# Splitting the attention maxima into bf16 rows after the transpose instead of before it

### What is the reference?

```python
q = _apply_rope(proj(wq, bq), cos, sin)      # (B, 16, 512, 8); k likewise
att = jnp.einsum('bhtd,bhsd->bhts', q, k) * (1.0 / np.sqrt(D))
att = jnp.where(causal[None, None], att, NEG_BIG)
att = jax.nn.softmax(att, axis=-1)
y = jnp.einsum('bhts,bhsd->bhtd', att, v)
...
x = _layernorm(x + attention(x))
x = _layernorm(x + mx_linear(x))
```

### What was edited?

Before, VectorE wrote the high part and the rest of the 128x16 maxima as 128x32 bf16, and TensorE turned both in one bf16 matmul. Now TensorE transposes the f32 maxima themselves to 16x128 in PSUM, ScalarE's copy rounds them to the high row tile, and VectorE subtracts that from PSUM into a second row tile. The two tiles are sent with one transfer for each half and part, four in place of two. VectorE's subtraction stands behind slots (0,5), (1,5), (2,6) and (3,5), and at the start behind the fourth maximum of group 1.

```diff
--- before.py
+++ after.py
@@ -99,8 +99,7 @@
         val = [sb(f"val{i}", [P, NT, H, VW]) for i in range(2)]
 
         negmax = sb("negmax", [P, 2, 2, 2, NT])
-        negmax_part = sb("negmax_part", [P, 2, 2, 2, 2, NT], BF16)
-        maxrow = sb("maxrow", [32, 2, P], BF16)
+        maxrow = [sb(f"maxrow_{n}", [16, 2, P], BF16) for n in ("hi", "mid")]
         prob = [sb(f"prob{i}", [P, SLOTS, T]) for i in range(2)]
         ones_bf = prob[0][0:2 * NP, 0, 0:T // 2].bitcast(BF16)
         y_raw = sb("y_raw", [P, 2, T])
@@ -165,7 +164,6 @@
         max_full = sem("max_full")
         max_done = sem("max_done")
         max_hi_done = sem("max_hi_done")
-        max_split = sem("max_split")
         exp_full = sem("exp_full")
         exp_done = sem("exp_done")
         masked = sem("masked")
@@ -226,7 +224,8 @@
         ACT_AT = {"q_swap": (0, 5), "k_swap": (1, 7), "y_back": (1, 1), "q_hi": (1, 2), "q_mid": (1, 6), "k_hi": (2, 4), "k_mid": (2, 9),
                   "xd": (3, 8), "norm1": [(2, 0), (2, 1), (2, 2), (2, 3)],
                   "norm2": [(0, 8), (0, 9), (1, 0), (1, 2)]}
-        DVE_AT = {"stats2": (0, 2), "moments2": (0, 4), "q_cos": (0, 6), "shift2": (0, 8),
+        DVE_AT = {"max_mid": [(0, 5), (1, 5), (2, 6), (3, 5)],
+                  "stats2": (0, 2), "moments2": (0, 4), "q_cos": (0, 6), "shift2": (0, 8),
                   "stats1": (1, 6), "moments1": (1, 7), "k_cos": (1, 8), "shift1": (2, 0),
                   "block_scales": (2, 4), "binades": (2, 6), "magic": (2, 7), "lower": (3, 4)}
         POOL_AT = {"deviation2": (0, 5), "q_sin": (0, 7), "q_sum": (0, 8), "bias1": (1, 2), "q_rest": (1, 4), "q_lo": (1, 9),
@@ -321,9 +320,10 @@
 
             use.emptied(sp)
             for s in range(2):
-                m = 64 * s + ROW
-                sp.dma_start(qs[par][m:m + 2, 2 * g:2 * g + 2, :], maxrow[16 * s:16 * s + 16, g % 2, :])\
-                    .then_inc(maxrow_in, 16)
+                for n in range(2):
+                    m = 64 * s + ROW + n
+                    sp.dma_start(qs[par][m:m + 1, 2 * g:2 * g + 2, :], maxrow[n][8 * s:8 * s + 8, g % 2, :])\
+                        .then_inc(maxrow_in, 16)
 
         def load_residual(sp, b):
             if not (is_at(b, 0)):
@@ -523,7 +523,7 @@
 
                 n = NG * SLOTS * b + SLOTS * g + k
                 if k == 0:
-                    pe.wait_ge(maxrow_in, 32 * (NG * b + g + 1))
+                    pe.wait_ge(maxrow_in, 64 * (NG * b + g + 1))
                 if not (is_at(b, 0) and g == 0 and k < 2):
                     pe.wait_ge(exp_done, n - 1)
                 if k < 4:
@@ -562,11 +562,10 @@
 
             def turn_max(b, g, use):
 
-                pe.wait_ge(max_split, NG * b + g + 1)
+                pe.wait_ge(max_done, SLOTS * (NG * b + g + 1))
                 use.take(pe)
-                nc.tensor.matmul(use.ps[0:32, 0:P],
-                                 negmax_part[:, g % 2, :, :, :, :].rearrange("p s a q i -> p (s a q i)"),
-                                 ident_bf[:, :], start=True, stop=True).then_inc(use.full, 1)
+                nc.tensor.transpose(use.ps[0:16, 0:P], negmax[:, g % 2, :, :, :].rearrange("p s q i -> p (s q i)"),
+                                    ident).then_inc(use.full, 1)
 
             def turn_y(b, g, use):
                 pe.wait_ge(y_copied, NG * b + g + 1)
@@ -687,8 +686,8 @@
                 n = NG * b + g
                 use.filled(act)
                 if not (is_at(b, 0) and g == 0):
-                    act.wait_ge(maxrow_in, 32 * n)
-                nc.scalar.activation(maxrow[:, g % 2, :], use.ps[0:32, 0:P], ACT.Copy).then_inc(use.free, 1)
+                    act.wait_ge(maxrow_in, 64 * n)
+                nc.scalar.activation(maxrow[0][:, g % 2, :], use.ps[0:16, 0:P], ACT.Copy).then_inc(max_hi_done, 1)
 
             def exponentials(b, g, k):
                 n = NG * SLOTS * b + SLOTS * g + k
@@ -823,14 +822,11 @@
                     reduce(nm[:, :, u - 8, 1], bank[:, :].rearrange("p (h w) -> p h w", h=2))\
                         .then_inc(max_done, 1)
 
-            def split_maxima(b, g):
-
-                n = NG * b + g + 1
-                dve.wait_ge(max_done, SLOTS * n)
-                hi, whole = negmax_part[:, g % 2, :, 0, :, :], negmax[:, g % 2, :, :, :]
-                V.tensor_copy(hi, whole).then_inc(max_hi_done, 1)
-                dve.wait_ge(max_hi_done, n)
-                V.tensor_tensor(negmax_part[:, g % 2, :, 1, :, :], whole, hi, ALU.subtract).then_inc(max_split, 1)
+            def split_maxima(b, g, use):
+
+                dve.wait_ge(max_hi_done, NG * b + g + 1)
+                V.tensor_tensor(maxrow[1][:, g % 2, :], use.ps[0:16, 0:P], maxrow[0][:, g % 2, :], ALU.subtract)\
+                    .then_inc(use.free, 1)
 
             def norm_y(b, g, use):
 
@@ -949,10 +945,10 @@
             rotate_sin(dve, 1, 1)
             for u in range(SLOTS):
                 row_maxima(0, 0, u)
-            split_maxima(0, 0)
             for u in range(SLOTS):
                 row_maxima(0, 1, u)
-            split_maxima(0, 1)
+                if u == 3:
+                    split_maxima(0, 0, BEFORE["max"])
 
             def body(b, par):
                 first, last = is_at(b, 0), is_at(b, B - 1)
@@ -961,13 +957,11 @@
                     for k in range(SLOTS):
                         if g < 2:
                             row_maxima(b, g + 2, k)
-                            if k == SLOTS - 1:
-                                split_maxima(b, g + 2)
                         elif not last:
                             row_maxima(b + 1, g - 2, k)
-                            if k == SLOTS - 1:
-                                split_maxima(b + 1, g - 2)
                         what = order.get((g, k))
+                        if (g, k) == DVE_AT["max_mid"][g] and not (last and g == NG - 1):
+                            split_maxima(*((b, g + 1) if g < NG - 1 else (b + 1, 0)), misc_use(b, "max", g))
                         if what == "y":
                             if last and g > 0:
                                 misc_use(b, "y", g - 1).emptied(dve)
```

### Where does the old version spend its time?

One profiled execution on the slowest core, in us unless ns is written; L12 is line 12 of the kernel. 1 busy time (PEld: TensorE's weight loads), 2 busy tenths in 40 slices (PEclk: granted clock), 3 DMA queues, 4 the chain that ended last, 5 costly groups with the idle time before them and its releaser, 6 DMA issues.

```text
span 428.0 us, 8169 instructions
## 1 busy us (share of the span) xinstructions
PE 351.3 (82%) x2817; PEld 184.0 (43%) x2817; DVE 350.4 (82%) x847; ACT 269.8 (63%) x526; POOL 257.7 (60%) x323
## 2 busy tenths in 40 slices
PE   4437999998979988998979988998979999987502
PEld 2113545553445543453445544453445555532301
DVE  3949998888979899888979898888978999853472
ACT  3420878676757876577757876577747676877121
POOL 7082556365875579466875579476864376539451
PEclk9757999999999999999999999999999999999955
DMA  4394701651047021651049111652046000000000
GB/s 162 104 143 116 110 16 35 134 97 38 2 105 131 6 64 37 124 81 61 4 106 118 18 62 39 130 74 64 2 104 110 27 1 3 28 26 26 0 25 26
DMA packets 27377, 27.41 MB, mean 64 GB/s; under 512 B 4072, under 2 KB 25192, under 8 KB 26664
## 3 DMA queue, kind: packets, MB, share of 16 engines
q1 hardware_dynamic: 25368, 25.31, 28.3%
q10 hardware_dynamic: 1968, 1.58, 1.9%
HBM read 17.96 MB, written 8.39 MB: 62 GB/s over the span
## 4 chain that ended last, share of the span: by engine, by line
PE 47%; DVE 23%; ACT 10%; DMA 7%; POOL 6%; issue 4%; SPq 3%; ACTq 0%; POOLq 0%; DVEq 0%
PE val_ps L557 12%; PE exp_ps L537 12%; DVE negmax L813 9%; PE max_ps L516 9%; PE misc L486 4%; ACT prob L698 4%; DMA qs<-maxrow 4%; PE max_ps L519 3%; ACT rot_b L673 3%; PE misc L479 3%; PE misc L472 3%; ACT x L710 2%; POOL rnd L1088 2%; DVE negmax_part L833 2%; POOL part L451 2%
## 5 line engine op out<-in xcount | busy, mean ns | idle before, releaser
L813 DVE TENSOR_REDUCE negmax<-max_ps 128x1 f32<-128x384 f32 (+2 forms) x448 | 215.8, 528 | 33.6 <-PE max_ps L519 31.9
L698 ACT ACTIVATE prob<-exp_ps 128x512 f32<-128x512 f32 x320 | 183.6, 594 | 69.8 <-PE exp_ps L537 66.7
L1058 POOL TENSOR_SCALAR_AFFINE_SELECT prob<-prob 128x512 f32<-128x512 f32 (+1 forms) x160 | 88.7, 558 | 119.1 <-ACT prob L698 118.4
L537 PE MATMUL exp_ps<-qs,ks 128*128 128x128 bf16 (+3 forms) x512 | 122.6, 302 | 20.0 <-ACT prob L698 13.9
L516 PE MATMUL max_ps<-ks,qs 128*128 128x384 bf16 (+3 forms) x512 | 125.1, 308 | 13.3 <-DMA ks<-k_parts 9.8
L557 PE MATMUL val_ps<-prob,val 128*32 128x512 f32 (+3 forms) x1024 | 88.6, 441 | 1.0 <-POOL prob L1058 1.0
L537 PEld LDWEIGHTS exp_ps<-qs,ks 128*128 128x128 bf16 x512 | 41.0, 97 | 102.9 <-ACT prob L698 73.4
L519 PE MATMUL max_ps<-causal_bf,ident_bf 128*128 128x256 bf16 (+1 forms) x320 | 82.2, 257 | 0.0
L516 PEld LDWEIGHTS max_ps<-ks,qs 128*128 128x128 bf16 x512 | 49.4, 99 | 35.5 <-issue 12.2
L710 ACT ACTIVATE x<-x,nmr,rstd 128x128 f32<-128x128 f32 x60 | 28.7, 487 | 31.2 <-DVE nmr L869 31.2
L519 PEld LDWEIGHTS max_ps<-causal_bf,ident_bf 128*128 128x128 bf16 x320 | 32.0, 100 | 19.9 <-issue 1.4
(11 more groups left out here) (82 smaller groups left out, 378.8 us busy)
## 6 DMA issues: line engine op xcount, KB each, us to landing
ks<-k_parts SPq DMA_DIRECT2D x42, 128.0 KB, 4.9
q_parts<-part SPq DMA_DIRECT2D x24, 128.0 KB, 1.8
k_parts<-part SPq DMA_DIRECT2D x21, 128.0 KB, 1.8
qs<-q_parts SPq DMA_DIRECT2D x14, 192.0 KB
xT<-xT SPq DMA_DIRECT2D x8, 256.0 KB, 3.2
x_res<-x SPq DMA_DIRECT2D x8, 256.0 KB, 4.3
y<-x SPq DMA_DIRECT2D x8, 256.0 KB, 2.4
qs<-q_parts SPq DMA_DIRECT2D x14, 128.0 KB
```

The costliest lines, as they stand in the source:

```text
L537: last = nc.tensor.matmul(exp_ps[k % 2][:, at:at + T - j * P], ks[par][:, p, s, j * P:(j + 1) * P], qs[par][:, p, j * P:T], start=True, st ...
L698: nc.scalar.activation(prob[g % 2][:, k, :], exp_ps[k % 2][:, :], ACT.Exp, scale=EXP_SCALE).then_inc(exp_done, 1)
L813: return V.tensor_reduce(to, scores, X, ALU.max, negate=True)
L1058: G.affine_select(out=at, in_=at, compare_op=ALU.is_ge, fill=0.0, base=0, pattern=pattern, channel_multiplier=-1).then_inc(masked, 1)
```

### How long did it take before?

| what | before |
|---|---|
| median of 3 runs | 430.59 us (430.02 to 431.18) |
| the profiled execution | 429.75 us, span 428.0 us |
| PE busy | 351.3 us, 82% |
| VectorE (DVE) busy | 350.4 us, 82% |
| ScalarE (ACT) busy | 269.8 us, 63% |
| GpSimd (POOL) busy | 257.7 us, 60% |
| chain that ended last | PE 47%, DVE 23%, ACT 10%, DMA 7%, POOL 6%, issue 4%, SPq 3% |
| TensorE's granted clock, mean | 0.95 |

### Did it help?

Slower: a run takes 3.3% more time than it did.

The changed kernel takes 445.68 us (median of 4, 441.25 to 447.76) beside 430.88 us before: 1.033 of the time, 95% interval 1.024 to 1.043, slower. The forecast was 428.0 us, and the range of 420 to 438 us doesn't hold the result. The profiled execution took 441.25 us, span 439.5 us. It is the fastest of the four, so the trace shows 11.5 of the 14.8 us; the other three (spans 441.6, 445.8 and 445.2 us) left only times and mean clocks.

The account below looks back on a forecast made before the run. No single engine binds the steady loop (VectorE and TensorE each 82% busy), so order within groups decides. Net gain 0.7 us a batch, 4.9 us over seven, less 2.3 us at the start: 2.6 us faster, 428.0 us, range 420 to 438.

Parts of the forecast that it names:

- The gain on VectorE: At the group ends: cast and subtraction leave VectorE, 1.6 plus 0.9 less 0.3 us, so 2.2 us a batch gained.
- the estimated 0.25 to 0.29: VectorE's one added subtraction of 16x128 from PSUM for each group, put at 0.25 to 0.29 us.
- the cost of the send: Rows sent in four transfers, last row 1.24 us later: 1.2 us at each batch's turn, 0.3 us for group 1.
- group 1's: Send behind VectorE's slot 5, partly hidden, 0.3 us; rival: not hidden, 2 us later each batch, 440 us; slower 0.35.
- a loss of 2.3 us at the start: Start: subtraction behind four maxima of 528 ns, less the split's 1.03 us, plus 1.24 us of issues: about 2.3 us lost.

### Why it was slower and not faster

**The main cause is the number of transfers, not the split.** The change cuts the send of the maxima rows from two transfers into four. They are issued one behind the other from one queue, every issue holds it for 0.62 to 0.64 us, and the first softmax matmul of the next group of heads can't start before the last has landed. With four transfers and nothing else changed, the kernel before took 448.93 us (431.19 with two). With two transfers in place of four, of a new shape, and nothing else changed, the changed kernel took 419.97 us (445.68 with four). So the change of form gains 11 us and the two more transfers take 26 us from it.

**The gain on VectorE was forecast about right.** I counted 2.2 us a batch (one sequence, four groups of heads, 0 to 3) for VectorE's split leaving the ends of the groups. With two transfers a batch in the middle of the run takes 45.5 us in place of 47.8, 2.3 us less, of which up to 0.3 can be the shorter send at the turn of the batch. VectorE's new subtraction took 268 ns, inside the estimated 0.25 to 0.29.

**The step that failed is the cost of the send.** I counted 1.2 us a batch, for the one group (0) whose send already stood on the chain of waits, took group 1's as mostly hidden (0.3 us), and didn't count group 3's at all. In the changed kernel TensorE's wait at group 0 grew from 0.8 us to 1.5 or 1.7, and the step over it (from one copy of the rows by ScalarE to the next) even became shorter, 11.7 to 12.1 us in place of 13.0. The loss in the middle of the run came in the step over the start of group 3, which I had put at nothing. Three things were off:

- *Group 3 had little slack, and I never computed it.* Before, its first softmax matmul started 3.5 us after the rows' copy had ended. A send of two transfers needs about 2.5 us from issue to matmul (at the start of group 0, 218.16 to 220.63 us), which leaves about 1 us. The change starts the send 2.3 us later (VectorE comes to the subtraction behind four row maxima and the block scales) and makes it 1.3 to 1.5 us longer, and in the middle of the run TensorE waits 2.4 to 2.7 us there. The step into group 3 grew from 8.9 to 12.5 us. With two transfers it is 9.1 us.
- *A wait costs more than its length.* In the changed kernel the step into group 3 takes 10.6 us in a batch where TensorE's clock stays up behind the wait, and 12.2 to 12.5 us where it falls to 1.2 GHz for about 4 us. With four transfers in the old form a batch takes 49.1 and 50.7 us in the two cases. That is 1.6 us or more on top of the wait each time, as much as the added transfers cost by themselves. That TensorE has these two clocks is also what the Trainium skill says ("TensorE: Matmul & The Clock Gate", What's actually happening), and this trace agrees, with a granted clock of 0.50 from 214.0 to 217.3 us and 1.00 from 218 to 223 us.
- *At group 3 the two delays share one slack.* Four transfers alone, in the old form, left the step into group 3 at 8.9 us. The late start in the new form, with two transfers, makes it 9.1, and both together make it 12.5. Over a whole run four transfers cost 18 us in the old form and 26 us in the new one. That difference isn't explained by this alone: in the four batches in the middle they cost 9.7 and 9.5 us of the two spans, since the old form pays at the start of group 0 (15.9 us in place of 13.0) what the new one pays at group 3. The excess of the new form lies in the second batch (3.0 against 0.6 us) and behind the sixth (7.2 against 3.0 us), and no experiment takes it apart. The late start by itself costs little: with two transfers, moving the subtraction one slot earlier gave 418.56 us against 419.97, which isn't clear of noise, and leaving the subtraction out gave 419.54.

**Where the time of the traced execution went.** Of the 11.5 us between the spans 4.9 lie in the first batch, 0.7 in the second, 0.1 in the four in the middle together, and most of the rest, 5.4, in the last two and the tail. In the middle the changed kernel gains 0.8 to 1.3 us on each of three steps and gives 3.6 us back on the fourth, so there the loss is hidden in an even balance. In the first and the last batches it isn't. I had forecast a loss of 2.3 us at the start, where VectorE's subtraction stands behind four row maxima, and the first step from copy to copy did grow from 8.5 to 10.7 us. That the size fits is luck: with two transfers, and the same four maxima ahead, the step takes 8.6 us. The growth of 2.2 us is 1.5 us of later rows (the first softmax matmul comes 6.8 us after the start of the copy, not 5.3) and 0.7 us of the lower clock behind that. The other steps of that batch lost 2.7 us more, 1.9 of them in group 3's.

**Group 1 came out as forecast.** Its rows start later, but TensorE waits at most 1.0 us for them in the middle of the run, as before the change (0.9 us), and the step over its start became shorter by 0.8 us in three of four batches. Only in the last batch does it wait more, 1.7 us.

What stays open: the other three executions of the changed kernel took 2.4 to 6.5 us more than the traced one. More falls of the clock, at 1.6 us each, would do that, but no trace shows them, and the mean clocks bear it out in part at most: two of the three have 0.922 and 0.926 beside 0.930 in the traced one, but the third, with 447.74 us, has 0.934. Nor is it known what decides whether the clock falls behind a wait of 2.4 us.

### What carries over to other kernels?

When a change moves work from an engine to where a result is sent from, count the transfers it makes of one, and for every place that waits for them compute the slack from the trace before, not only for those that already stand on the chain: here one place had 1 us and the change took 3.6 to 3.8. Small transfers from one queue add up by their issue, 0.51 to 0.64 us each here with 2 or 4 KB, so shape the tiles such that one transfer carries what is needed (here two with a stride of 64 partitions on the side of the destination, in place of four, saved 26 us). And split an effect by a two by two of its parts: the form of the split and the number of transfers had opposite signs, 11 us gained and 18 to 26 lost, and only their sum shows in the plain comparison.

### What did the runs show of the hardware?

The granted clock can fall behind a wait of TensorE of 2.3 to 2.7 us, and doesn't always. In the changed kernel it stayed at 1.00 behind waits of 2.42 us at 118.97 us, 2.41 us at 310.52 us and 2.73 us at 355.66 us, the longest of all, and behind waits of 2.42 us at 165.64 and 261.71 us it fell, to 0.57 and 0.61 in the windows of 4 us behind. Behind its waits of 1.5 to 1.7 us at the starts of group 0 in the middle of the run it never fell, but in the first batch it did behind one of 1.3 us, at 43.13 us. A long wait isn't needed either. With two transfers and the subtraction one slot earlier the clock fell at 210.8 and 303.0 us, and without the subtraction at 121.4, 213.5 and 305.7 us, each time at two waits of 0.8 and 1.2 us that end 1.7 us apart. In the first of these kernels the step with the fall took 14.1 us in place of 13.1 to 13.2. While it is down a group of eight f32 value matmuls takes 1.93 us; the same group takes 1.06 us at the full clock.

A transfer from SyncE with 8 source partitions into one destination partition held the queue for 0.62 to 0.64 us in most cases (2 KB; 0.7 us and more in a few near the start). The form before, 16 source partitions into two neighbouring ones, with 4 KB, held it for 0.61 to 0.63 us, and 16 into two destination partitions that lie 64 apart, also with 4 KB, for 0.49 to 0.54 us. So among these three forms it is neither the bytes nor the number of partitions that sets the time.
